# A graph network: the next pass's message sums between the two layers of the present pass

**Profiler page.** One profiled execution on the slowest core, in us unless ns is written; L12 is line 12 of the kernel. 1 busy time (PEld: TensorE's weight loads), 2 busy tenths in 40 slices (PEclk: granted clock), 3 DMA queues, 4 the chain that ended last, 5 costly groups with the idle time before them and its releaser, 6 DMA issues. The chain is left out here.

```text
span 7231.1 us, 122681 instructions
## 1 busy us (share of the span) xinstructions
PE 4914.3 (68%) x28328; PEld 4136.1 (57%) x28328; DVE 5128.2 (71%) x18329; ACT 3326.7 (46%) x7881; POOL 2346.5 (32%) x2593
## 2 busy tenths in 40 slices
PE   2798888888898888888886454412200576666776
PEld 1677777777777777777775444411200465554554
DVE  4787878888778877887874466737648776666665
ACT  1565666666566666666653444521102343332332
POOL 2532222222222222222211444560130223443675
PEclk8899999999999999999998676655555788888888
DMA  2322222222222222222211244321223222221221
GB/s 73 122 95 86 80 85 85 86 80 87 84 86 80 87 85 85 84 84 84 88 70 54 73 134 119 100 65 37 56 53 89 79 70 61 68 67 58 72 72 49
DMA packets 421476, 573.86 MB, mean 79 GB/s; under 512 B 61163, under 2 KB 263766, under 8 KB 421038
## 3 DMA queue, kind: packets, MB, share of 16 engines
q1 hardware_dynamic: 379278, 491.53, 19.8%
q0 software_dynamic: 41760, 77.68, 4.3%
HBM read 193.27 MB, written 377.12 MB: 79 GB/s over the span
## 5 line engine op out<-in xcount | busy, mean ns | idle before, releaser
L1949 PE MATMUL d_pt<-ident,d_z 128*128 128x128 f32 x5880 | 860.6, 282 | 321.3 <-ACT d_hT L1601 141.9
L386 PE MATMUL pt<-ident,z 128*128 128x128 f32 x2400 | 472.2, 329 | 803.6 <-DVE z L943 303.4
L1975 PE MATMUL d_o<-c,d_hT 128*128 128x256 f32 x3920 | 949.0, 381 | 0.0
L1949 PEld LDWEIGHTS d_pt<-ident,d_z 128*128 128x128 f32 x5880 | 688.7, 144 | 442.1 <-ACT d_hT L1601 143.8
L1975 PE MATMUL d_o<-w,d_hT 128*128 128x256 f32 (+1 forms) x4704 | 940.4, 347 | 0.0
L1611 ACT ACTIVATE d_hT<-d_pt,aff 128x512 f32<-128x512 f32 x980 | 709.9, 774 | 413.2 <-PE d_pt L1949 412.6
L386 PEld LDWEIGHTS pt<-ident,z 128*128 128x128 f32 x2400 | 337.8, 168 | 905.9 <-DVE z L943 318.7
L1975 PEld LDWEIGHTS d_o<-w,d_hT 128*128 128x128 f32 x4704 | 796.8, 193 | 99.2
L1975 PEld LDWEIGHTS d_o<-c,d_hT 128*128 128x128 f32 x3920 | 755.2, 193 | 126.5
L401 PE MATMUL o<-w,hT 128*128 128x256 f32 (+1 forms) x3200 | 815.0, 398 | 0.0
L1809 DVE BATCH_NORM_STATS2 d_st<-d_o 128x6 f32<-128x256 f32 x1960 | 702.1, 415 | 95.6 <-PE d_o L1975 92.9
(11 more groups left out here) (265 smaller groups left out, 9864.0 us busy)
## 6 DMA issues: line engine op xcount, KB each, us to landing
t_h<-d_z SPq DMA_DIRECT2D x392, 256.0 KB, 2.2
t_z<-d_z SPq DMA_DIRECT2D x196, 512.0 KB, 2.7
xin<-resid SPq DMA_DIRECT2D x250, 128.0 KB, 2.2
t_gat<-d_row SPq DMA_DIRECT2D x98, 272.0 KB, 2.1
t_z<-z SPq DMA_DIRECT2D x100, 256.0 KB, 2.0
z<-t_z SPq DMA_DIRECT2D x100, 256.0 KB
t_gat<-d_row SPq DMA_DIRECT2D x98, 260.0 KB, 2.1
d_xin<-in_x SPq DMA_DIRECT2D x98, 256.0 KB, 2.7
```

Of the source, the lines that this page charges most:

```text
L386: ins = t.transpose(PT[s][:, c - h, j * P:(j + 1) * P], chunks[c](j), ident[:, :])
L1949: ins = t.transpose(d_PT[b][:, j * P:(j + 1) * P], rows[:, j, c * D:(c + 1) * D], ident[:, :])
L1975: ins = t.matmul(o[:, j, :], hT[:, c, rows], w[:, 0:width], start=(c == 0 and not bias), stop=(c == len(weights) - 1 and (j == js - 1 or n ...
```

**Old kernel.**

| | before |
|---|---|
| median time, us | 7234.38 |
| lowest and highest time, us | 7227.62 to 7236.74 |
| the profiled execution's own time, us | 7232.9 |
| its span, us | 7231.1 |
| busy, share of the span: PE, DVE, ACT, POOL | 68%, 71%, 46%, 32% |
| PE idle until the rows that DVE makes at L943, us in all | 303.4 |
| DVE, sums and rows of one stream, round 5, us (from 5771.31 to 5773.56) | 2.25 |
| DVE, one sum of output and residual in round 7 (L1018), us | 0.42 |

**Computes.**

```python
def _sage_layer(h, W1, b1, g1, bt1, W2, b2, g2, bt2):
    h = jax.nn.relu(_ln(h @ W1 + b1, g1, bt1))
    h = h @ W2 + b2
    if g2 is not None:
        h = jax.nn.relu(_ln(h, g2, bt2))
    return h
...
for p in params:                       # three layers: rounds 5, 6 and 7 of the kernel
    agg = jax.ops.segment_sum(h[src], dst, num_segments=n)
    hc = jnp.concatenate([(agg - h) * norm, h], axis=1)
    h = _sage_layer(hc, *p)
```

**Change tried.** The bodies of the rounds on DVE and ACT are cut into three parts. In rounds 5, 6 and 7 a new driver runs them in another order: the first part of pass i + 1 (DVE: affine or relu of the messages, sums, rows; ACT: the scaling of a pass's own rows) between the middle part of pass i (normalising layer a's outputs; on ACT both layers' copies out of PSUM) and its last part (layer b's outputs). In the other rounds the order is as before. The sums and rows get semaphores of their own, and PE's layer a now waits in rounds 5 to 7 for the finished outputs of the same stream in the pass before.

```diff
+AHEAD = (5, 6, 7)
...
+        def run_ahead(r, eng, first, middle, rest):
...
+            first(0)
...
+            with eng.Fori(0, SLOT_PASSES - 1) as i:
+                led.i = i
+                middle(i)
+                led.i = i + 1
+                first(i + 1)
+                led.i = i
+                rest(i)
...
+            middle(SLOT_PASSES - 1)
...
+            first(SLOT_PASSES)
...
+            rest(SLOT_PASSES - 1)
...
+            middle(SLOT_PASSES)
+            rest(SLOT_PASSES)
...
-                        ins.then_inc(z_dve[s].sem, z_dve[s].counts((s, "a")))
+                        ins.then_inc(z_sum[s].sem, z_sum[s].counts((s, "a")))
...
-            in_round(r, v, body)
+            if r not in AHEAD:
+                def body(i):
+                    sums(i)
+                    middle(i)
+                    rest(i)
+
+                in_round(r, v, body)
+                return
+            run_ahead(r, v, sums, middle, rest)
...
-                    made = z_dve if key == "a" or r >= 5 else z_act
+                    made = z_sum if key == "a" else z_dve if r >= 5 else z_act
...
+                        if key == "a" and r in AHEAD:
+                            read = done if r == 7 else z_dve
+                            t.wait_ge(read[s].sem, read[s].at((s, "out"), led.i, back=1))
...
-            in_round(r, a, body)
+            if r not in AHEAD:
+                def body(i):
+                    own_norm(i)
+                    layers(i)
+                    sent(i)
+
+                in_round(r, a, body)
+                return
+            run_ahead(r, a, own_norm, layers, sent)
```

More of the change, by code:

```diff
@@ L314, in build @@
         hnorm = pair("hnorm")
+        z_sum = pair("z_sum")
+        vec_sum = pair("vec_sum")
         joined = sig("joined")
@@ L658, in in_round_ahead @@
             body(SLOT_PASSES, ())
+        def run_ahead(r, eng, first, middle, rest):
+            led.part(f"round{r}", SLOT_PASSES)
+            led.replay, led.i = True, 0
+            first(0)
+            led.replay = False
+            with eng.Fori(0, SLOT_PASSES - 1) as i:
[5 more added lines that the diff above has]
+                rest(i)
+            led.replay, led.i = True, SLOT_PASSES - 1
+            middle(SLOT_PASSES - 1)
+            led.replay = False
+            led.part(f"round{r} tail", 1)
+            led.i = 0
+            first(SLOT_PASSES)
+            led.part(f"round{r}", SLOT_PASSES)
+            led.replay, led.i = True, SLOT_PASSES - 1
+            rest(SLOT_PASSES - 1)
+            led.replay = False
+            led.part(f"round{r} tail", 1)
+            led.i = 0
+            middle(SLOT_PASSES)
+            rest(SLOT_PASSES)
         def fetched(eng, signal, s, before, r, i, per=1):
@@ L711, in free @@
                 if r == 3:
-                    sp.wait_ge(z_dve[s].sem, z_dve[s].at((s, "a"), led.i))
+                    sp.wait_ge(z_sum[s].sem, z_sum[s].at((s, "a"), led.i))
                     carry(sp)
@@ L849, in dve_sums @@
                 v.wait_ge(joined.sem, joined.at(0, led.i))
[L850 to L853, removed]
+                v.tensor_tensor(joint[0][:, 0:w], joint[0][:, 0:w], joint[1][:, 0:w], ALU.add).then_inc(vec_sum[s].sem, vec_sum[s].counts(("both", s)))
+                v.wait_ge(vec_sum[s].sem, vec_sum[s].at(("both", s), led.i))
+                v.tensor_tensor(acc[s][:, 0, 0:w], PT[s][:, 0, 0:w], joint[0][:, 0:w], ALU.add).then_inc(vec_sum[s].sem, vec_sum[s].counts(("joint", s)))
+                v.wait_ge(vec_sum[s].sem, vec_sum[s].at(("joint", s), led.i))
                 v.tensor_copy(acc[s][:, 1, 0:w], acc[s][:, 0, 0:w]).then_inc(msg_used.sem, msg_used.counts(s))
@@ L864, in join @@
                                               in1=joint[j][:, 0:w], op0=ALU.mult, op1=ALU.add)
-            add(0, acc[(s - 1) % NS][:, 1, 0:w]).then_inc(vec[s].sem, vec[s].counts(("acc", s, 0)))
-            v.wait_ge(vec[s].sem, vec[s].at(("acc", s, 0), led.i))
+            add(0, acc[(s - 1) % NS][:, 1, 0:w]).then_inc(vec_sum[s].sem, vec_sum[s].counts(("acc", s, 0)))
+            v.wait_ge(vec_sum[s].sem, vec_sum[s].at(("acc", s, 0), led.i))
             add(1, acc[s][:, 0, 0:w]).then_inc(msg_used.sem, msg_used.counts(s))
@@ L875, in dve_affine @@
         def dve_affine(v, s, what, view, g, b, relu=True):
[L877 to L880, removed]
+            v.tensor_tensor(view, view, bcast(wide2[g][:, :]), ALU.mult).then_inc(vec_sum[s].sem, vec_sum[s].counts((what, "g", s)))
+            v.wait_ge(vec_sum[s].sem, vec_sum[s].at((what, "g", s), led.i))
+            v.tensor_tensor(view, view, bcast(wide2[b][:, :]), ALU.add).then_inc(vec_sum[s].sem, vec_sum[s].counts((what, "b", s)))
+            v.wait_ge(vec_sum[s].sem, vec_sum[s].at((what, "b", s), led.i))
             if relu:
-                v.tensor_scalar(view, view, 0.0, None, ALU.max).then_inc(vec[s].sem, vec[s].counts((what, "r", s)))
-                v.wait_ge(vec[s].sem, vec[s].at((what, "r", s), led.i))
+                v.tensor_scalar(view, view, 0.0, None, ALU.max).then_inc(vec_sum[s].sem, vec_sum[s].counts((what, "r", s)))
+                v.wait_ge(vec_sum[s].sem, vec_sum[s].at((what, "r", s), led.i))
         def heads(t, n):
@@ L903, in dve_round, with sums @@
             names = AFFINE.get(r)
-            def body(i):
+            def sums(i):
                 here = streams(i)
@@ L913, in body @@
                     if r in (0, 2, 5) and not (tail and s == 1):
-                        v.tensor_scalar(msg[s][:, :, 0:D], msg[s][:, :, 0:D], 0.0, None, ALU.max).then_inc(vec[s].sem, vec[s].counts(("msg", s)))
-                        v.wait_ge(vec[s].sem, vec[s].at(("msg", s), led.i))
+                        v.tensor_scalar(msg[s][:, :, 0:D], msg[s][:, :, 0:D], 0.0, None, ALU.max).then_inc(vec_sum[s].sem, vec_sum[s].counts(("msg", s)))
+                        v.wait_ge(vec_sum[s].sem, vec_sum[s].at(("msg", s), led.i))
                     if n and not (tail and s == 1):
@@ L921, in body @@
                             ins = v.tensor_copy(edge_row(i, s, j, D, D + n), p)
-                        ins.then_inc(vec[s].sem, vec[s].counts(("weighted", s)))
-                        v.wait_ge(vec[s].sem, vec[s].at(("weighted", s), led.i))
+                        ins.then_inc(vec_sum[s].sem, vec_sum[s].counts(("weighted", s)))
+                        v.wait_ge(vec_sum[s].sem, vec_sum[s].at(("weighted", s), led.i))
                     dve_sums(v, r, i, s)
@@ L953, in body @@
                                                          in1=acc[s][:, j, D:D + n], op0=ALU.add, op1=ALU.add)
-                        ins.then_inc(vec[s].sem, vec[s].counts(("den", s)))
-                        v.wait_ge(vec[s].sem, vec[s].at(("den", s), led.i))
+                        ins.then_inc(vec_sum[s].sem, vec_sum[s].counts(("den", s)))
+                        v.wait_ge(vec_sum[s].sem, vec_sum[s].at(("den", s), led.i))
                         v.tensor_tensor(tmp[s][:, :, :], tmp[s][:, :, :], acc[s][:, :, 0:D], ALU.add)
-                        v.reciprocal(den[s][:, :, 0:n], den[s][:, :, 0:n]).then_inc(vec[s].sem, vec[s].counts(("recip", s)))
-                        v.wait_ge(vec[s].sem, vec[s].at(("recip", s), led.i))
+                        v.reciprocal(den[s][:, :, 0:n], den[s][:, :, 0:n]).then_inc(vec_sum[s].sem, vec_sum[s].counts(("recip", s)))
+                        v.wait_ge(vec_sum[s].sem, vec_sum[s].at(("recip", s), led.i))
                         for j in range(J):
@@ L961, in body, with middle @@
                                                   heads(den[s][:, j, 0:n], n), ALU.mult)
-                        ins.then_inc(z_dve[s].sem, z_dve[s].counts((s, "a")))
+                        ins.then_inc(z_sum[s].sem, z_sum[s].counts((s, "a")))
+            def middle(i):
+                here = streams(i)
                 if r in (1, 2, 4, 5, 6, 7):
@@ L982, in body @@
                         wait_xin(v, r, i, s)
-                        v.wait_ge(z_dve[s].sem, z_dve[s].at((s, "a"), led.i))
+                        v.wait_ge(z_sum[s].sem, z_sum[s].at((s, "a"), led.i))
                         v.tensor_tensor(X[s][:, :, :], xin[s][:, :, :], Z[s][0][:, :, 0:D], ALU.add).then_inc(vec[s].sem, vec[s].counts(("x", s)))
@@ L999, in body, with rest @@
                         dve_norm(v, s, "b", lambda j: O[s][:, j, :], zview(s, 1, 0, H2)).then_inc(z_dve[s].sem, z_dve[s].counts((s, "b")))
+            def rest(i):
+                here = streams(i)
                 for s in here:
@@ L1055, in act_round, with own_norm @@
         def act_round(a, r):
-            def body(i):
-                here = streams(i)
-                for s in here if r >= 5 else ():
+            def own_norm(i):
+                for s in streams(i) if r >= 5 else ():
                     w = SUMW[r]
@@ L1068, in body, with layers @@
                     ins.then_inc(hnorm[s].sem, hnorm[s].counts(s))
+            def layers(i):
```

(6 more changed lines are left out.)

**Estimate beforehand.** A loop through TensorE and VectorE bounds each pass, with TensorE idle at the turn. 11 turns x 21.5 = 237 us plus 33 us for slower transposes, 270 on 7234, give 7504 us; 8 in 10 between 7430 and 7570 us.

**Outcome.** The edit cost 4.3% of the run time.

The changed kernel takes 7538.45 us (median of 4 runs, 7536.08 to 7541.89) against 7232.4 us before (median of 4, 7227.62 to 7236.74): 1.0427 times as long, with a 95% interval of 1.0414 to 1.044. The profiled execution has a span of 7534.4 us, 303.3 us more than before. It went where the change acts. Two answers of busy time by stretch, of the kernel before and of the changed one, follow; the three stretches run from TensorE's first row of rounds 5, 6 and 7 to that of the next, the last one to the end. Columns: stretch, length, busy time with the number of instructions of TensorE, of its weight loads, of VectorE, ScalarE and GpSimd, then the granted TensorE clock, DMA share, GB/s.

The account below looks back on a forecast made before the run.

Parts of the forecast that it names:

- Round 6, forecast 7.9 us a turn: Turn between passes in round 6: TensorE would start its first layer at 6304.5 instead of 6296.61, 7.9 us later per pass.
- The term for VectorE: Round 6 turn: four streams' sums of 4.62 us end at 6300.9, then about 3.6 us until TensorE may start.
- Round 7, forecast 10.4 us a turn: Turn in round 7: four sums and one 0.42 us addition after 6713.8 give 6732.9 against 6722.50, 10.4 us later.
- Round 5, forecast 3.2 us: Turn in round 5: sums of 2.25 us a stream; TensorE starts near 5776.9 instead of 5773.69, 3.2 us later.
- The stall for ScalarE's scaled rows: Round 5 turn: VectorE's sums would first wait some 2 us for ScalarE's scaled rows.
- The slower transposes after a longer idle time: TensorE's transposes after each turn, at half speed (1.11 us against 0.60): an estimated 1 us a turn added.
- the 33 us for the clock: Slower transposes after longer idle times: 1 us a turn over rounds 5 to 7, 33 us in all.
- The other side: Second layer and finish cover the sums; only the first stream's leave each turn, 125 us: 7110 us; any faster outcome 0.05.

**Why the prediction was right, and where its sizes were off.**

The prediction was slower, 7504 us, between 7430 and 7570 us; measured were 7538.45 us. The mechanism held; that the number came so near is in part luck, since terms that were too small and one that did not come at all partly cancel, as the sum below shows.

**The main cause: four streams' sums stand ahead of the finish that TensorE waits for.** Before, at the turn of a pass, VectorE finished the second layer's outputs, then summed the first stream, and TensorE went on; the other three streams' sums ran beside its first layer, unseen. Now all four lie between the second layer and its finish, and TensorE's next first layer waits for that finish, which reads the outputs in PSUM (TensorE's output memory) that the layer will write over. With VectorE's order alone put back the kernel took 7288.3 us, 250 us less than with the change; with only two streams' sums ahead of the finish it took 7277.8, with only one 7199.1. TensorE's busy time in the three rounds did not grow (1077 us, before 1082); its idle time at a turn went from 8.09 to 16.06 us in round 6.

**Round 6, forecast 7.9 us a turn, measured 10.2.** The term for VectorE, four streams' sums of 4.62 us and then some 3.6 us of finish before TensorE may start, was right: TensorE's idle time grew by 7.97 us. The step that was missing is ScalarE's: its copy of the first transposes stands behind the four rstd of the finish (reciprocal deviations), and came 3.66 us after the transposes started instead of 1.15, which adds 2.5 us. From there to the second stream's transposes TensorE takes 6.27 us instead of 6.54, which gives 0.3 us back.

**Round 7, forecast 10.4 us a turn, measured 13.7.** VectorE's sums were taken at 4.6 us a stream, and the first one took 9.6 us beside GpSimd's operations on the own rows (multiply by gamma, add beta). With these left out a pass took 51.28 us, which is what the forecast says from the first turn of before (6763.40 - 6722.50 = 40.9, and 40.9 + 10.4 = 51.3). The kernel before already paid for this in its later passes: its idle time at a turn in round 7 rises from 5.3 to 8.1 us, and there the same operations of VectorE are long beside the same ones of GpSimd (1.59, 1.64 and 1.37 us for 0.69, 0.69 and 0.43). The forecast had read one early turn for all. (Its terms as printed, 6713.8 + 4 x 4.62 + 0.42, come to 6732.7 and not 6732.9, which changes nothing here.)

**Round 5, forecast 3.2 us, measured 3.95.** The stall for ScalarE's scaled rows, forecast at some 2 us, is 2.26 us; the idle time grew by 2.95 us. (The forecast's terms, 2, 4 x 2.25 and 3.6 us, come to 14.6 us and not to the 15.0 between its 5761.9 and 5776.9; the trace has 14.8.) The remaining 1 us is put down to ScalarE's late copy: the first products start 4.30 us after the first transposes (5861.97 - 5857.67), before 3.19 (5776.88 - 5773.69). No run changed that copy alone.

**The slower transposes after a longer idle time, forecast 1 us a turn.** They did not come. The first transposes of a pass take 1.11 us after 8.09 us of idle time and after 16.06 us alike, at a granted clock of 0.50, the lower of the two levels (1.2 GHz), and it is at 1.00 again from the second stream's transposes on in both kernels (0.60 us at 6306.76 before, 0.60 us at 6344.76 after). The turn of before had already brought it down. The granted clock of the three rounds fell from 0.82, 0.85 and 0.84 to 0.79, 0.79 and 0.77 while the busy time did not rise: the lower mean comes with the longer idle time, and the work behind it is no slower than before.

Over 11 turns each, 2.3 us more in round 6, 3.3 us in round 7 and 0.75 us in round 5, less the 33 us for the clock, make 25 + 36 + 8 - 33 = 36 us; the time lies 34 us above the forecast. Without the 33 us the forecast would have been 7471 us, 67 us short, and still inside its range.

**ScalarE's part of the change** had no price in the forecast outside round 5. In the full change its scaling is hidden in round 6, by the trace: ScalarE had been idle for 13.77 us when it made the first rstd of the finish. By itself it is not: the kernel that kept only ScalarE's new order beside the new wait took 7288.3 us, 55 us more than before, the one with the new wait alone 7236.1 us (1.0006 times the time before, 0.9996 to 1.0015). Its 3.29 us of scaling stand ahead of the rstd that the finish needs. So 250 us for VectorE's order and 52 us for ScalarE's are what came off when they were put back one after the other, and not two independent prices. What VectorE's order costs without ScalarE's was not run, and by the order of the program it could not be in rounds 5 and 6: the next pass's rows would wait for a scaling that stands behind an rstd that waits for VectorE's own later work.

**The other side**, that the second layer would cover the sums (7110 us), is true of one stream in round 6 alone. With one stream's sums ahead round 6 fell by 44.7 us, rounds 5 and 7 rose by 4.6 and 6.9 us, and the kernel took 7199.1 us, 0.9951 times the time before (0.9935 to 0.9968).

**What to carry to other kernels.**

An engine works in the order of its program, so work moved into a gap must be measured against that gap: here TensorE's second layer ran on for 3 to 6 us after VectorE's last normalisation, and 19 us (6310.11 to 6329.16 in round 6) were put into it, ahead of the one result that the next pass waits for. Before moving work, ask behind what it was hidden already (three of the four streams' sums were), and what stands behind its new place on the same engine. Move as much as the gap holds, and look at each stage by itself. In round 6 the second layer ran on for 6.1 us: one stream's sums of 4.6 us gained 44.7 us there, two streams' lost 1.8 us and four streams' 110.9 us. In round 7 it ran on for 3.3 us, and none paid: one, two and four streams' sums lost 6.9, 51.4 and 146.7 us; there GpSimd's operations on the own rows stretched the sums as well, and for one and two streams the two causes were not separated.

**What the runs showed of the hardware that was not expected.**

Operations of VectorE and GpSimd that both work on tiles in SBUF hold each other up. Beside GpSimd's tensor_tensor on 128x512 f32, VectorE's tensor_tensor on the same shape took 1.64 us instead of 0.69, its tensor_scalar 1.37 instead of 0.43, its scalar_tensor_tensor up to 1.30 instead of 0.48, and GpSimd's own up to 1.71 instead of 1.27. GpSimd's issues of gathers beside the same sums in round 6 left VectorE's times as they are (0.68, 0.69 and 0.43 us), though two of those issues took 1.78 us and the others 0.94 to 1.18; no run says why. The Trainium skill, page "SBUF — State Buffer", section "Who interferes with whom", says that a VectorE instruction with two SBUF inputs contends with a GpSimd instruction that reads SBUF, and that whoever issues first has the shared ports for its whole instruction while the other blocks. The trace agrees for tensor_tensor: VectorE's, started at 7148.72 beside a GpSimd operation that ran from 7148.32 to 7149.82, ended at 7150.36, 0.54 us after it, and was stretched by 0.95 us. The tensor_scalar reads one tile and lies outside that sentence; that it is held up too is shown by its 1.37 us alone.
